# Maximum chunks of 512, 512, 512 and 61 columns in three matmul groups per step, in place of four chunks of 400

**Profile.** How to read it: one execution, slowest core, us unless ns; L and a number is a source line. 1 busy time by engine, 2 the same in 40 slices (tenths; PEclk the granted TensorE clock), 3 DMA queues, 4 the chain that set the end, 5 groups by cost and what they waited for, 6 DMA issues and landing times.

```text
span 149.8 us, 3198 instructions; the slowest of 8 cores (147.6 to 149.8 us)
## 1 busy us (share of the span) xinstructions
PE 142.1 (95%) x1293; PEld 107.2 (72%) x1293; DVE 94.0 (63%) x175; ACT 88.3 (59%) x178; POOL 53.6 (36%) x63
## 2 busy tenths in 40 slices
PE   7599979999899999999999999999999999999992
PEld 7494457795576677777777787777777788788761
DVE  0114796698779478966864884776776655253752
ACT  3014559971197596875856948939938854920240
POOL 4515993542009561061151330520610610518110
PEclk9959999999999999999999999999999999999999
DMA  4899600066500000000000000000000000000000
GB/s 84 179 255 288 228 24 7 10 169 173 147 4 2 4 2 0 4 0 0 4 0 0 0 4 0 0 4 0 0 4 0 2 4 0 0 4 0 0 2 22
DMA packets 4845, 6.12 MB, mean 41 GB/s; under 512 B 835, under 2 KB 4238, under 8 KB 4830
## 3 DMA queue, kind: packets, MB, share of 16 engines
q1 hardware_dynamic: 4302, 5.47, 13.6%
q10 hardware_dynamic: 528, 0.44, 1.2%
HBM read 4.55 MB, written 0.08 MB: 31 GB/s over the span
## 4 chain that ended last, share of the span: by engine, by line
PE 78%; DVE 9%; DMA 4%; ACT 4%; POOL 2%; issue 1%; SPq 0%; DVEq 0%
PE val_ps L993 21%; PE val_ps L994 18%; PE val_ps L996 16%; DVE mx L709 5%; DMA cT_raw<-in_ctxT 4%; PE sc_ps L963 4%; PE max_ps L942 4%; PE val_ps L865 3%; PE max_ps L885 3%; POOL p_lo L296 2%; PE sc_ps L865 2%; ACT p L563 1%; PE val_ps L853 1%; PE val_ps L885 1%; ACT p_hi L565 1%
## 5 line engine op out<-in xcount | busy, mean ns | idle before, releaser
L993 PE MATMUL val_ps<-aug,p_hi 128*128 128x269 f16 (+1 forms) x260 | 71.9, 280 | 0.1
L994 PE MATMUL val_ps<-aug,p_hi 128*128 128x269 f16 (+1 forms) x260 | 71.4, 278 | 0.0
L996 PE MATMUL val_ps<-aug,p_lo 128*128 128x269 f16 x240 | 66.7, 278 | 0.0
L709 DVE TENSOR_REDUCE mx<-max_ps 128x2 f32<-128x800 f32 (+1 forms) x36 | 35.6, 990 | 21.1 <-PE max_ps L942 21.1
L563 ACT ACTIVATE p<-sc_ps 128x1024 f32<-128x1024 f32 (+1 forms) x40 | 34.9, 872 | 12.0 <-PE sc_ps L963 11.9
L565 ACT ACTIVATE p_hi<-sc_ps 128x1024 f16<-128x1024 f32 (+1 forms) x40 | 34.9, 872 | 0.0
L302 POOL COPY aug<-v_parts 128x208 f16<-128x208 f16 (+2 forms) x21 | 9.2, 440 | 65.3 <-PE val_ps L994 65.3
L993 PEld LDWEIGHTS val_ps<-aug,p_hi 128*128 128x128 f16 (+1 forms) x260 | 25.4, 98 | 8.9 <-issue 0.7
L994 PEld LDWEIGHTS val_ps<-aug,p_hi 128*128 128x128 f16 (+1 forms) x260 | 25.5, 98 | 3.6
L296 POOL TENSOR_TENSOR p_lo<-p,p_hi 128x1024 f16<-128x1024 f32 x11 | 24.6, 2242 | 7.9 <-ACT p_hi L565 7.9
L996 PEld LDWEIGHTS val_ps<-aug,p_lo 128*128 128x128 f16 x240 | 23.4, 98 | 4.2
(11 more groups left out here) (131 smaller groups left out, 133.1 us busy)
## 6 DMA issues: line engine op xcount, KB each, us to landing
c_rows<-in_ctx SPq DMA_DIRECT2D x3, 512.0 KB, 11.1
cT_raw<-in_ctxT SPq DMA_DIRECT2D x2, 416.0 KB, 8.5
k_stack<-k_hi SPq DMA_DIRECT2D x8, 103.8 KB, 2.4
cT_raw<-in_ctxT SPq DMA_DIRECT2D x2, 208.0 KB, 4.9
k_stack<-k_lo SPq DMA_DIRECT2D x4, 103.8 KB, 2.5
image_sb<-in_image SPq DMA_DIRECT2D x1, 400.5 KB, 3.6
cT_raw<-in_ctxT SPq DMA_DIRECT2D x1, 349.0 KB, 9.2
values_sb<-in_values SPq DMA_DIRECT2D x1, 228.0 KB, 10.0
```

Of the source, the lines that this page charges most:

```text
L709: nc.vector.tensor_reduce(mx[:, :, c], max_banks(m, c)[:, :, 0:n], AX.X, ALU.max).then_inc(max_free, 1)
L993: nc.tensor.matmul(acc, hi, x_hi, start=(s == 0), stop=False)
L994: last = nc.tensor.matmul(acc, hi, x_lo, start=False, stop=(s == NT - 1))
L996: nc.tensor.matmul(acc, p_lo[:, par, a, s, :], x_hi, start=False, stop=False)
```

**Starting point.**

| | before |
|---|---|
| time, median of 3 | 151.56 us (151.56 to 151.93) |
| the profiled execution: its time / span of the slowest core | 151.6 us / 149.8 us |
| spans of the eight cores | 147.6 to 149.8 us |
| PE busy | 142.1 us (95%) |
| DVE busy | 94.0 us (63%) |
| ACT busy | 88.3 us (59%) |
| POOL busy | 53.6 us (36%) |
| DMA | mean 41 GB/s, nearly all in the first third |

**Reference program.**

```python
# x (4, 256, 160), ctx (4, 1601, 256); 20 heads of 8; the last 4 rows of ctx are image tokens
q, k_t, v_t = heads(x @ W_q), heads(text_ehs @ W_k), heads(text_ehs @ W_v)
probs_t = softmax(einsum('bhsd,bhtd->bhst', q, k_t) * 8 ** -0.5)     # t runs over 1597 text tokens
text_out = einsum('bhst,bhtd->bhsd', probs_t, v_t)
k_ip, v_ip = heads(ip_ehs @ W_k_ip), heads(ip_ehs @ W_v_ip)
qsem = l2norm(einsum('bhst,bte->bhse', probs_t, text_ehs))           # 256 more columns per head
sem = einsum('bhse,bne->bhsn', qsem, l2norm(ip_ehs))
probs_ip = softmax(einsum('bhsd,bhnd->bhsn', q, k_ip) * 8 ** -0.5 + 0.5 * sem) * spatial_mask
out = (text_out + probs_ip @ v_ip) @ W_out + b_out + x
```

**Change tried.** In steps 2 to 7, which compute the maxima of pairs 4 to 9, the chunks are 512, 512, 61 and 512 columns, and the three wide ones stand at places 1, 6 and 14. The chunk of 61 goes, for both heads, into columns 384 to 511 of `val_ps[1]`, a bank whose first 269 columns hold the second head's sums; its first matmul stands ahead of the second wide chunk, its second one behind the scores of that place, after a wait for the first. In steps 2 to 8 the score units stand at 1, 6, 14 and 14 in place of 1, 6, 11 and 16, the turn at 20 in place of 23, the last `p_lo` subtraction at 22 in place of 24, and ScalarE reads the first head's values ahead of the third exponential unit, not the fourth.

```diff
--- before.py
+++ after.py
@@ -60,7 +60,11 @@
     MC = 400
     M_CUT = [slice(c, min(c + MC, T)) for c in range(0, T, MC)]
     NCH = len(K_CUT)
-    assert len(M_CUT) == NCH and all(m.stop <= k.stop for m, k in zip(M_CUT, K_CUT))
+    WIDE = 512
+    WIDE_CUT = [slice(0, WIDE), slice(WIDE, 2 * WIDE), slice(3 * WIDE, T), slice(2 * WIDE, 3 * WIDE)]
+    SHORT = 2
+    assert len(M_CUT) == len(WIDE_CUT) == NCH and all(m.stop <= k.stop for m, k in zip(M_CUT, K_CUT))
+    assert 0 < T - 3 * WIDE <= 64
     UNITS = (NT + 3) // 4
     KINDS = ROWS // DH
     MAX_ROWS = (KINDS - 1, 2 * KINDS - 1)
@@ -183,6 +187,7 @@
         row_read = [sem(f"row_read{a}") for a in range(2)]
         val_read = [sem(f"val_read{a}") for a in range(2)]
 
+        short_half = sem("short_half")
         ip_pe, ip_dve = sem("ip_pe"), sem("ip_dve")
 
         post_dve, post_pool, post_act, post_pe, y_out = (sem(n) for n in (
@@ -229,6 +234,15 @@
         def max_banks(m, c):
 
             return sc_ps[0] if m < 2 and c % 2 == 1 else max_ps
+
+        def wide(m):
+
+            return m >= 4
+
+        def max_cut(m, c):
+            return WIDE_CUT[c] if wide(m) else M_CUT[c]
+
+        short_max = val_ps[1][:, 384:512].rearrange("p (a c) -> p a c", a=2)
 
         MAX_AFTER = {(1, 0): ("v", 4)}
 
@@ -346,6 +360,12 @@
                     if lo_places[u] is not None and not lo_on_pool(n, u):
                         work.append((lo_places[u], 4, "lo", n, u))
 
+            def wide_maximum(n, places, turn):
+
+                first, second, third = places
+                work.extend([(first, 1, "max", n, 0), (second, 1, "max", n, 1), (second, 3, "short", n), (third, 1, "max", n, 3),
+                             (third, 2, "parts", n), (turn, 0, "turn", n), (turn, 1, "rows", n)])
+
             if m == 0:
                 maximum(1, (0, 2, 4, 6), 10)
                 score(1, (12, 15, 18, 21), (18, 0, None, None))
@@ -355,11 +375,11 @@
                 score(2, (5, 10, 15, 19), (12, 0, 24, None))
                 maximum(3, (5, 10, 15, 19), 24)
             elif m + 1 < PAIRS:
-                score(m + 1, (1, 6, 11, 16), (7, 0, 20, 24))
+                score(m + 1, (1, 6, 14, 14), (7, 0, 20, 22))
                 if m == 2:
                     work.append((2, 0, "lo", 2, 3))
                 if m + 2 < PAIRS:
-                    maximum(m + 2, (1, 6, 11, 16), 23)
+                    wide_maximum(m + 2, (1, 6, 14), 20)
             if m == PAIRS - 2:
                 work.extend([(0, 0, "copies"), (3, 0, "products"), (4, 0, "blocks"), (14, 0, "ips")])
             if m == PAIRS - 1:
@@ -595,7 +615,7 @@
                 exp_unit(1, u)
             read_values(0, 1)
             for m in range(1, PAIRS - 1):
-                first = 3
+                first = 2 if m > 1 else 3
                 for u in range(UNITS):
                     if u == first:
                         read_values(m, 0)
@@ -705,8 +725,9 @@
 
             def chunk_max(m, c):
                 dve.wait_ge(max_scores, NCH * m + c + 1)
-                n = M_CUT[c].stop - M_CUT[c].start
-                nc.vector.tensor_reduce(mx[:, :, c], max_banks(m, c)[:, :, 0:n], AX.X, ALU.max).then_inc(max_free, 1)
+                cut = max_cut(m, c)
+                src = short_max if wide(m) and c == SHORT else max_banks(m, c)
+                nc.vector.tensor_reduce(mx[:, :, c], src[:, :, 0:cut.stop - cut.start], AX.X, ALU.max).then_inc(max_free, 1)
 
             def max_parts_out(m):
 
@@ -824,7 +845,7 @@
                 for place, _, kind, *args in sorted(step_work(m)):
                     if m == 0 and place < 12:
                         continue
-                    {"max": chunk_max, "parts": max_parts_out, "rows": max_to_rows, "lo": lo_part, "copies": ip_copies,
+                    {"max": chunk_max, "short": lambda n: chunk_max(n, SHORT), "parts": max_parts_out, "rows": max_to_rows, "lo": lo_part, "copies": ip_copies,
                      "blocks": ip_blocks, "ips": ip_scores_out}.get(kind, lambda *_: None)(*args)
             dve.wait_ge(image_landed, 16)
             post_norms(0, EARLY)
@@ -936,12 +957,28 @@
                     pe.wait_ge(max_free, (NCH + 1) * m + c - 1)
                 if (m, c) == (1, 1):
                     pe.wait_ge(exps, 3)
-                cut = M_CUT[c]
+                if wide(m) and c == 1:
+                    pe.wait_ge(val_read[1], m - 2)
+                    short_chunk(m, 0).then_inc(short_half, 1)
+                cut = max_cut(m, c)
                 for a in range(2):
                     rows = slice(at + a * ROWS, at + a * ROWS + ROWS)
                     last = nc.tensor.matmul(banks[:, a, 0:cut.stop - cut.start], q_stack[rows, quad, :],
                                             k_stack[rows, quad, cut], start=True, stop=True)
                 last.then_inc(max_scores, 1)
+
+            def short_chunk(m, a):
+
+                quad, at = pair_rows(m)
+                rows = slice(at + a * ROWS, at + a * ROWS + ROWS)
+                cut = max_cut(m, SHORT)
+                return nc.tensor.matmul(short_max[:, a, 0:cut.stop - cut.start], q_stack[rows, quad, :],
+                                        k_stack[rows, quad, cut], start=True, stop=True)
+
+            def short_done(m):
+
+                pe.wait_ge(short_half, sum(wide(i) for i in range(m + 1)))
+                short_chunk(m, 1).then_inc(max_scores, 1)
 
             def max_turn(m):
                 if m == 0:
@@ -979,6 +1016,8 @@
                 if n == 0 and s in FIRST_STARTS:
                     pe.wait_ge(v_cols, FIRST_STARTS.index(s) + 1)
                 if s == 0:
+                    if a == 1 and m + 2 < PAIRS and wide(m + 2):
+                        pe.wait_ge(max_free, (NCH + 1) * (m + 2) + SHORT + 1)
                     if n > 0:
                         pe.wait_ge(v_cols, columns_of(n))
                     if m >= 1:
@@ -1059,7 +1098,7 @@
                     max_turn(name[1])
                 if name[0] == "s":
                     score_unit(0, name[1])
-            kinds = {"max": max_chunk, "turn": max_turn, "s": score_unit, "products": ip_products, "ips": ip_scores_in,
+            kinds = {"max": max_chunk, "short": short_done, "turn": max_turn, "s": score_unit, "products": ip_products, "ips": ip_scores_in,
                      "text": lambda: post_turn_text(0), "project": lambda: post_project(0)}
             for m in range(PAIRS):
                 work = sorted(step_work(m))
```

**Outcome.** New time over old: 0.9871, so faster.

| | before | after |
|---|---|---|
| time, median | 151.57 us (151.56 to 151.93) | 149.75 us (149.16 to 150.11, 4 runs) |
| ratio to before | | 0.9871, 95% interval 0.9849 to 0.9894 |
| the profiled execution: its time / span | 151.6 / 149.8 us | 149.61 / 147.8 us |
| PE busy | 142.1 us (95%) | 141.7 us (96%) |
| DVE / ACT / POOL busy | 94.0 / 88.3 / 53.6 us | 94.1 / 89.0 / 56.7 us |

A forecast was written before the change was run, and what follows sets the result against it. TensorE was taken to set the time. Per step, 0.365 us less 0.055 and 0.03 to 0.1 left 0.21 to 0.28; six steps plus 0.2 in step 8 gave 1.5 to 1.9: 149.9 us, range 149.3 to 150.9.

The forecast's parts named there:

- Read TensorE's cost from the distances of starts: On TensorE, value matmuls start about 0.115 us apart; starts around a full group lie 0.55 us apart, so it costs about 0.435.
- the removed group: In each of six steps, one small group (397 columns, two scores) goes from TensorE's order, saving 0.365 us a step.
- A 512-column maximum hides behind the scores: In a group, eight scores put 512 columns on each half's rows, so a 512-column maximum beside them should hide.
- The third group grows by 0.055 us, the second by 0.03 to 0.1: Per step, two last scores add 128 columns (0.055 us) to the third group; the short chunk adds 0.03 to 0.1 to the second.
- Step 8, which has no maxima, gives about 0.2 us: Step 8 was to save about 0.2 us, on top of 1.3 to 1.7 us from the six steps.
- From the third group to the turn there are 2.45 us, and VectorE needs 2.3 for the maxima: Handover to the turn: six slots and the group give 2.45 us, finished maxima need 2.3, so it should just fit.
- The adverse case: Second short matmul's wait drains TensorE's queue, turn precedes maxima: over 0.4 us a step, about 152.4 us; slower overall, chance 0.06.

**Why the prediction was right, and what each step measured.**

The forecast was 149.9 us in a range of 149.3 to 150.9; measured were 149.75 us, 0.9871 of before (0.9849 to 0.9894).

Below, a group is the 32-row matmuls (maxima of one pair of heads, scores of another) that stand together between two value matmuls, which use all 128 rows; the turn is the matmul that makes the finished maxima into rows.

**The main cause is that TensorE, which sets the time, goes over to 32-row matmuls and back three times a step in place of four.** In the changed kernel with only the last two score matmuls put back into a group of their own, the time was 151.39 us, 1.0019 of the kernel before (0.9989 to 1.0048): the same columns in one group more, and the gain was gone within that interval. The steps of the three kernels are 10.50 us (before), 10.24 (changed) and 10.48 (group put back). So 0.24 of the 0.26 us that a step lost is the fixed price of a group. The other 0.02 us are what fewer exposed columns brought, 0.07 (a small group of 0.41 in place of 0.48 us), less the 0.05 of the short chunk. The small group shows the price by itself: two matmuls of 128 columns side by side took 0.41 us from the start of the value matmul ahead to the start of the one behind, where 0.115 is usual, and the turn, one matmul of 128 columns on all 128 rows, took 0.17. That is 0.24 us again. The wide maxima bring little time themselves; they make room for the gain, since only with them do three groups hold all the work. With the scores gathered in three groups but four chunks of 400 columns kept, a step took 10.57 us, 0.07 more than before.

- *Read TensorE's cost from the distances of starts.* This carried the sum. Durations would have misled: the sum of PE's busy time fell by 0.4 us only (142.1 to 141.7), the step by 0.26 us six times. The prediction took the removed group as 0.365 us as a whole, less the columns that moved elsewhere, and didn't say how much of it was fixed; the run with the group put back supplied that.
- *A 512-column maximum hides behind the scores.* It does: the first group took 0.55 us with 400 columns and 0.55 with 512. With the third maximum and its scores one slot (three value matmuls) apart, the two took 0.53 and 0.59 us where one group of both took 0.61, and the kernel 152.33 us.
- *The third group grows by 0.055 us, the second by 0.03 to 0.1.* Measured 0.06 and 0.05. Without the short chunk of 61 columns, the second group took 0.54 in place of 0.60 us and a step 10.19 in place of 10.24.
- *Step 8, which has no maxima, gives about 0.2 us.* The prediction gave no sum for this. Measured 0.23, the price of a group again. The image work that now stands at the same place has no part in it: with the last scores put back into a group of their own, and the image work still beside the other scores, the three pieces cost 1.10 us, as they did apart in the kernel before (1.08).
- *From the third group to the turn there are 2.45 us, and VectorE needs 2.3 for the maxima.* There were 2.48 and it needed 2.26; TensorE didn't wait. The adverse case, a drained queue and a late turn for over 0.4 us a step, did not happen in any step.

The Trainium skill, page "TensorEngine Tiling (Array Packing)", section "Tiling Modes", says that changing the tiling mode drains TensorE, while different tiles of one mode run in parallel. The trace agrees with both: where nothing else delays it, a 32-row matmul behind a value matmul starts 0.21 us after it in place of 0.115, while the turn and the image work, which are not 32-row matmuls, start 0.11 to 0.12 us after it, and maxima and scores on different rows start within 0.01 us of each other.

What was misjudged lay in an experiment. The score side alone, with four chunks of 400 columns, was expected at 151.7 us and took 153.03: its turn and VectorE's subtractions behind it (the `p_lo` work) were placed a slot too late, and TensorE waited 0.24 us in two steps and 0.8 us in step 8. With the last chunk, the turn and the subtractions one slot (0.34 us) earlier it took 151.72 us, 1.0011 of before (0.9996 to 1.0025). VectorE is busy about 63% of the span, and still one slot of delay for these three cost some 1.3 us by the medians: what counts is its slack at the handover, not its share.

**What to carry to other kernels.**

Where small-row matmuls are strewn between full ones, count the switches first: each visit cost about 0.24 us here on top of its columns. Gather them into as few groups as the PSUM banks and the engine that reads them allow, put work on different rows side by side in one group, and price the group by its longer side. Then check at each handover that the engine behind is still in time; a schedule with one more slot of delay can lose more than a group brings.

**What the runs showed of the hardware that was not expected.**

A group costs, between the starts of the value matmuls around it and by the columns of its longer side, 0.41 us for 128, 0.48 for 397, 0.53 to 0.55 for 512, 0.59 to 0.61 for 640. From 128 to 640 columns it grows by 0.2 us, so at 128 columns the fixed part is most of it. The entry takes about 0.21 us in place of 0.115, whatever the group holds, in each of the groups shown that follow a value matmul and wait for nothing. That is 0.1 of the 0.24 us. The rest lies behind the entry, and no run here shows what it consists of. Matmuls on 80 or 128 rows in the same places enter at 0.11 to 0.12 us.
